# Values in full 32-bit products, with even and odd key tiles side by side in the array's columns

**Profile.** One profiled execution on the slowest core, in us unless ns is written; L12 is line 12 of the kernel. 1 busy time (PEld: TensorE's weight loads), 2 busy tenths in 40 slices (PEclk: granted clock), 3 DMA queues, 4 the chain that ended last, 5 costly groups with the idle time before them and its releaser, 6 DMA issues.

```text
span 1658.2 us, 23771 instructions; the slowest of 8 cores (1651.1 to 1658.2 us)
## 1 busy us (share of the span) xinstructions
PE 1543.5 (93%) x8988; PEld 1312.5 (79%) x8988; DVE 1032.6 (62%) x1783; ACT 935.8 (56%) x1723; POOL 559.9 (34%) x506
## 2 busy tenths in 40 slices
PE   4889898999999999999998989999999999799997
PEld 4678897775788888888877878888888777678876
DVE  6227796524576666768756347777777866644553
ACT  2237784227766666667713457777667832355552
POOL 0136672120333334334311143443444411323220
PEclk9899999999999999999999999999999999889999
DMA  3410002321000000000042100000000021300002
GB/s 118 124 39 1 1 2 100 120 61 30 20 10 10 10 10 20 11 1 1 1 140 99 48 29 10 10 18 13 11 11 1 1 80 64 99 26 26 23 10 58
DMA packets 20993, 60.83 MB, mean 37 GB/s; under 512 B 2928, under 2 KB 3952, under 8 KB 20752
## 3 DMA queue, kind: packets, MB, share of 16 engines
q1 hardware_dynamic: 17728, 51.70, 10.3%
q10 hardware_dynamic: 3152, 7.61, 1.2%
HBM read 52.22 MB, written 7.08 MB: 36 GB/s over the span
## 4 chain that ended last, share of the span: by engine, by line
PE 73%; DVE 11%; ACT 7%; issue 4%; DMA 3%; POOL 1%; SPq 0%; ACTq 0%; DVEq 0%; POOLq 0%
PE pvb L693 12%; PE ptb L663 9%; PE pjb L433 5%; PE pjb L434 5%; PE pjb L435 5%; PE scb L433 4%; PE scb L434 3%; PE scb L435 3%; PE scb L646 3%; PE scb L727 3%; PE scb L648 3%; DVE negmax L1210 3%; PE scb L647 3%; PE scb L728 3%; PE scb L729 3%
## 5 line engine op out<-in xcount | busy, mean ns | idle before, releaser
L1364 POOL TENSOR_SCALAR probs<-probs,rinv 128x1024 f32<-128x1024 f32 (+2 forms) x312 | 295.9, 950 | 541.4 <-DVE rinv L1215 540.9
L1210 DVE TENSOR_REDUCE negmax<-scb 128x1 f32<-128x1024 f32 (+2 forms) x312 | 313.4, 1005 | 183.0 <-PE scb L648 133.8
L933 ACT ACTIVATE high<-ptb 128x512 fp32r<-128x512 f32 (+2 forms) x528 | 279.5, 572 | 198.7 <-PE ptb L663 196.9
L1223 DVE TENSOR_TENSOR low<-ptb,high 128x512 fp32r<-128x512 f32 (+2 forms) x528 | 326.4, 652 | 16.8 <-ACT high L933 14.5
L940 ACT ACTIVATE probs<-scb,negmax 128x1024 f32<-128x1024 f32 (+2 forms) x312 | 294.8, 945 | 53.2 <-DVE negmax L1210 51.8
L1319 POOL TENSOR_TENSOR wlow<-wraw,whigh 128x768 fp32r<-128x768 f32 x82 | 151.3, 1845 | 467.2 <-ACT whigh L777 467.1
L663 PE MATMUL ptb<-ident,probs 128*128 128x128 f32 x1992 | 274.3, 275 | 25.7 <-DVE low L1223 25.3
L663 PEld LDWEIGHTS ptb<-ident,probs 128*128 128x128 f32 x1992 | 233.0, 141 | 69.5 <-issue 38.7
L693 PE MATMUL pvb<-high,vop 128*128 128x256 f32 (+1 forms) x983 | 250.9, 293 | 8.9 <-DVE low L1223 4.7
L693 PE MATMUL pvb<-low,vop 128*128 128x256 f32 (+1 forms) x983 | 240.1, 282 | 0.0
L693 PEld LDWEIGHTS pvb<-high,vop 128*128 128x128 f32 x983 | 187.4, 191 | 11.3 <-issue 5.6
(11 more groups left out here) (153 smaller groups left out, 2550.3 us busy)
## 6 DMA issues: line engine op xcount, KB each, us to landing
wraw<-wq_in SPq DMA_DIRECT2D x24, 384.0 KB, 3.5
wraw<-wo_in SPq DMA_DIRECT2D x24, 384.0 KB, 3.6
wraw<-wk_in SPq DMA_DIRECT2D x20, 384.0 KB, 3.1
wraw<-wv_in SPq DMA_DIRECT2D x20, 384.0 KB, 2.9
x_mid<-x ACTq DMA_DIRECT2D x12, 512.0 KB, 4.9
probs<-x_mid SPq DMA_DIRECT2D x12, 512.0 KB, 4.1
x<-xT_in SPq DMA_DIRECT2D x6, 512.0 KB, 11.0
x<-mask_in SPq DMA_DIRECT2D x1, 3072.0 KB, 20.4
```

The costliest lines, as they stand in the source:

```text
L933: act.activation(split_of(high, kind, g, cols), bank_of(kind, g, b, cols), ACT.Copy).then_inc(S["high_done"], 1)
L1210: dve.tensor_reduce(negmax[:, g % COLS:g % COLS + 1], score_of(kind, g, t), AX.X, ALU.max, negate=True).then_inc(S["max_done"], 1)
L1223: dve.tensor_tensor(split_of(low, kind, g, cols), bank_of(kind, g, b, cols), split_of(high, kind, g, cols).bitcast(F32), ALU.subtract) \
L1364: pool.tensor_scalar(prob, prob, rinv[:, g % COLS:g % COLS + 1], 1.0, ALU.mult, ALU.mult) \
```

**Timings so far.**

| | before |
|---|---|
| time, median of 3 runs | 1670.68 us (1669.94 to 1672.09) |
| the profiled execution | 1659.97 us, span 1658.2 us on the slowest core |
| PE busy (TensorE matmul) | 1543.5 us, 93% of the span |
| DVE (VectorE) / ACT (ScalarE) / POOL (GpSimd) busy | 1032.6 / 935.8 / 559.9 us |
| values, L693, PE busy | 250.9 us of `high`, 240.1 us of `low`, in `pvb`, 983 records each |
| scores into probabilities' turn, L663, PE busy | 274.3 us |
| `high` parts, L933, ACT | 528 of 572 ns, 279.5 us |
| `low` parts, L1223, DVE | 528 of 652 ns, 326.4 us |
| stretch 640 to 900 us (dense layer 1) | PE busy 254.16 of 260 us, DVE 182.23, ACT 150.26 |
| stretch 1080 to 1300 us (dense layer 2) | PE busy 208.86 of 220 us, DVE 166.46, ACT 158.60 |
| stretch 140 to 265 us (local layer 0) | PE busy 114.57 of 125 us, DVE 104.11, ACT 98.19 |

**Computes.**

```python
def layer(x):
    qkv = group_norm(x) @ w_qkv                      # all in float32
    q, k, v = split_heads(qkv)                       # 12 heads of 64
    attn = (q * 0.125) @ k.T                         # per head 1024 x 1024, (+ relative positions in layers 1, 3)
    attn = softmax(attn)                             # layer 0: only keys in a 7 x 7 window
    o = attn @ v                                     # <- the change acts here ("values")
    return x + merge_heads(o) @ w_out + b_out
```

**Patch.** The turned probabilities are no longer split: one plain 32-bit copy is made of each piece of `ptb`, by ScalarE for bank 0 (in the local layer for even tiles) and by VectorE for bank 1 (odd tiles). The values are kept as one plain 32-bit tile of 64 columns. Each product takes four query tiles at once (two in the quarter layer), moving up to 512 columns, and goes to output partitions 0 to 63 for an even key tile and 64 to 127 for an odd one. The two output halves are added as before. The lag of the turns goes from 4 to 6 and that of the values from 8 to 12 steps in the local layer, that of the values from 4 to 6 in the dense ones.

```diff
-TURN = (4, 2, 2)
-VALUE = (8, 4, 4)
+TURN = (6, 2, 2)
+VALUE = (12, 6, 4)
...
-SPLITS = (8, 4, 4)
-SPLIT_COLS = (4 * P, TOK, TOK)
+TURNED = (16, 6, 6)
+TURNED_COLS = (3 * P, TOK, TOK)
...
-        vop = sb("vop", [P, 2, QT, 2, 2, D], F32R)
+        vop = sb("vop", [P, 2, QT, 2, D])
...
-        high = sb("high", [P, 4, TOK], F32R)
-        low = sb("low", [P, 4, TOK], F32R)
+        turned = sb("turned", [P, 6, TOK])
+        rest_of = sb("rest_of", [P, 4, TOK], F32R)
...
                 def values(g):
...
-                    for kt in range(key_tiles(kind, t)[0], key_tiles(kind, t + 1)[-1] + 1):
-                        both = [i for i in range(2) if kt in key_tiles(kind, t + i)]
-                        at = key_place(kind, t, kt) * P
-                        for buf in (high, low):
-                            flat = buf[:].rearrange("p a b -> p (a b)")
...
-                            mm = pe.matmul(bank[:, 0, col + both[0] * P:col + (both[-1] + 1) * P],
-                                           vop[:, kv // 2 % 2, kt, kv % 2].rearrange("p a d -> p (a d)"), src,
-                                           start=first, stop=True, skip_group_check=True)
-                            first = False
+                    width, places = TURNED_COLS[kind], TURNED[kind]
+                    begun = [False, False]
+                    for kt in range(key_tiles(kind, t)[0], key_tiles(kind, t + group - 1)[-1] + 1):
+                        users = [j for j in range(group) if kt in key_tiles(kind, t + j)]
+
+                        runs = [[users[0]]]
+                        for j in users[1:]:
+                            if (g + j) % places:
+                                runs[-1].append(j)
                             else:
-                                src = flat[:, base + both[0] * width + at:base + both[0] * width + at + P]
+                                runs.append([j])
+                        side = kt % 2
+                        for run in runs:
...
+                            mm = pe.matmul(bank[side * D:(side + 1) * D, 0, run[0] * P:(run[-1] + 1) * P],
+                                           vop[:, kv // 2 % 2, kt, kv % 2], src,
+                                           start=not begun[side], stop=True, skip_group_check=True)
+                            begun[side] = True
...
-                def high_parts(g):
...
-                        act.activation(split_of(high, kind, g, cols), bank_of(kind, g, b, cols),
-                                       ACT.Copy).then_inc(S["high_done"], 1)
+
+                def read_turned(g):
+                    if kind == 0 and g % 2:
+                        return
...
+                    act.activation(turned_of(kind, g, cols), bank_of(kind, g, 0, cols), ACT.Copy) \
+                        .then_inc(S["read_act"], 1)
...
-                def low_parts(g):
...
-                        dve.tensor_tensor(split_of(low, kind, g, cols), bank_of(kind, g, b, cols),
-                                          split_of(high, kind, g, cols).bitcast(F32), ALU.subtract) \
-                            .then_inc(S["low_done"], 1)
+                def read_turned(g):
+                    if kind == 0 and g % 2 == 0:
+                        return
...
+                    dve.tensor_copy(turned_of(kind, g, cols), bank_of(kind, g, b, cols)).then_inc(S["read_dve"], 1)
```

More of the change, by code:

```diff
@@ L75 @@
 PAIR_DONE = ((3, 4, 5, 9, 10, 11), (1, 3, 5, 7, 9, 11))
-PAIR_STEP = ({90: 0}, {83: 0, 85: 1, 88: 2, 91: 3, 94: 4})
+PAIR_STEP = ({94: 0}, {81: 0, 84: 1, 87: 2, 90: 3, 93: 4})
 def head_at(kind, p):
@@ L93, in key_place @@
 def key_place(kind, t, kt):
-    return kt - (t - t % 2 - 1) if kind == 0 else kt
+    return kt - t + 1 if kind == 0 else kt
 class Fill:
@@ L142 @@
     "proj_ps": by_kind(12, 12, 6), "added0": by_kind(6, 6, 6), "added1": by_kind(6, 6, 0),
-    "value_ps": by_kind(*(t // 2 for t in TILES)),
+    "value_ps": by_kind(*(TILES[k] // OUT_TILES[k] for k in range(3))),
 }
@@ L148 @@
         RAISED[name] = tuple((len(blocks(layer)) - (0 if KINDS[layer] < 2 else CH)) // 2 for layer in range(LAYERS))
-for name, times in (("k_ps", 2), ("k_high", 4), ("k_low", 4), ("vt_ps", 2), ("vt_act", 2), ("v_ps", 2), ("v_high", 2),
-                    ("v_done", 2)):
+for name, times in (("k_ps", 2), ("k_high", 4), ("k_low", 4), ("vt_ps", 2), ("vt_act", 2), ("v_ps", 2), ("v_done", 2)):
     RAISED[name] = by_kind(*(times * n for n in KV))
@@ L153 @@
     RAISED[name] = by_kind(*TILES)
-for name in ("turned", "high_done", "low_done"):
-    RAISED[name] = by_kind(*(TILES[k] * BANKS[k] for k in range(3)))
+RAISED["turned"] = by_kind(*(TILES[k] * BANKS[k] for k in range(3)))
+for name in ("read_act", "read_dve"):
+    RAISED[name] = by_kind(*(TILES[k] * BANKS[k] // 2 for k in range(3)))
 AHEAD = {
@@ L161 @@
     "act": {"exp_done": 3},
-    "dve": {"low_done": 1},
+    "dve": {},
 }
@@ L199, in out_of @@
         g = s - VALUE[self.kind]
-        if g < 0 or g >= self.tiles or g % OUT_TILES[self.kind] != OUT_TILES[self.kind] - 2:
+        if g < 0 or g >= self.tiles or g % OUT_TILES[self.kind]:
             return None
@@ L273, in build @@
         rel_own_w = probs[0:D, 1, :].rearrange("p (r k) -> p r k", k=SIDE)
-        own_high = high[:].rearrange("p a b -> p (a b)")[:, 0:CH * OWN].rearrange("p (c q) -> p c q", c=CH)
-        own_low = low[:].rearrange("p a b -> p (a b)")[:, 0:CH * OWN].rearrange("p (c q) -> p c q", c=CH)
+        own_parts = rest_of[:].rearrange("p a b -> p (a b)")[:, 0:2 * CH * OWN].rearrange("p (i c q) -> p i c q", i=2, c=CH)
+        own_high, own_low = own_parts[:, 0], own_parts[:, 1]
+        turned_flat = turned[:].rearrange("p a b -> p (a b)")
         picked, own_normed = x[:, :, 0, OWN:2 * OWN], x[:, :, 0, 2 * OWN:3 * OWN]
@@ L321, in turned_cols, with turned_of @@
             return slice(b * HALF, (b + 1) * HALF)
-        def split_of(buf, kind, g, cols):
-            flat = buf[:].rearrange("p a b -> p (a b)")
-            at = (g % SPLITS[kind]) * SPLIT_COLS[kind]
-            return flat[:, at + cols.start:at + cols.stop]
+        def turned_of(kind, g, cols):
+            at = (g % TURNED[kind]) * TURNED_COLS[kind]
+            return turned_flat[:, at + cols.start:at + cols.stop]
         def bank_of(kind, g, b, cols):
@@ L336, in out_low @@
         def out_low(j):
-            return (high[:, 0], high[:, 1], low[:, 0], low[:, 1], high[:, 2], high[:, 3])[j]
+            if j < 4:
+                return rest_of[:, j]
+            return (sa, sl)[j - 4][:, 0:2].rearrange("p a b -> p (a b)")
         units = [Unit(layer) for layer in range(LAYERS)]
@@ L656, in turn @@
                         if kind == 0:
-                            pe.wait_ge(S["low_done"], u.at("low_done", g - 1))
-                        else:
-                            pe.wait_ge(S["low_done"], u.at("low_done", 2 * g - 1 + b))
+                            name = ("read_act", "read_dve")[g % 2]
+                            pe.wait_ge(S[name], u.at(name, g // 2))
+                        else:
+                            name = ("read_act", "read_dve")[b]
+                            pe.wait_ge(S[name], u.at(name, g))
                         for i, kt in enumerate(key_tiles(kind, t)):
@@ L669, in values @@
                     kv = kv_at(kind, p)
-                    pe.wait_ge(S["low_done"], u.at("low_done", (g + 2) * BANKS[kind]))
-                    i = g // OUT_TILES[kind]
+                    group = OUT_TILES[kind]
+                    i = g // group
                     bank = value_bank(kind, i)
[L673 to L677, removed]
+                    read = (g + group) * BANKS[kind] // 2
@@ L678, in values @@
+                    pe.wait_ge(S["read_act"], u.at("read_act", read))
+                    pe.wait_ge(S["read_dve"], u.at("read_dve", read))
+                    two = kind == 0 and i > OUT_BANKS0
+                    pe.wait_ge(S["o_dve"], u.at("o_dve", i - 1 if two else i))
+                    if kind == 0 and i == OUT_BANKS0 + 1:
+                        pe.wait_ge(S["k_low"], u.at("k_low", 4 * KV[kind]))
                     if t == 0 and kv % 2 == 0:
                         pe.wait_ge(S["v_done"], u.at("v_done", kv // 2 * 2 + 2))
-                    first = g % OUT_TILES[kind] == 0
@@ L681, in values @@
-                    width = SPLIT_COLS[kind]
-                    base = g % SPLITS[kind] * width
-                    col = g % OUT_TILES[kind] * P
-                    for kt in range(key_tiles(kind, t)[0], key_tiles(kind, t + 1)[-1] + 1):
-                        both = [i for i in range(2) if kt in key_tiles(kind, t + i)]
-                        at = key_place(kind, t, kt) * P
-                        for buf in (high, low):
-                            flat = buf[:].rearrange("p a b -> p (a b)")
-                            if len(both) == 2:
-                                src = flat[:, base:base + 2 * width].rearrange("p (i w) -> p i w", i=2)[:, :, at:at + P]
```

(76 more changed lines are left out.)

**Forecast.** TensorE was taken to bound the attention loops. Cheaper products (10 us dense, 8 local) and 15 us of waits back, less 1 or 2 for longer lags, made some 32 us: 1640 us, 8 in 10 within 1618 to 1668.

**After the run.** The kernel now needs 0.8% less time.

After the change the kernel takes 1657.66 us (median of 4 runs, 1654.08 to 1658.89), before it 1670.41 us (4 runs, 1669.94 to 1672.09). The ratio is 0.992 with a 95% interval of 0.9904 to 0.9937, so it is 10.5 to 16 us faster; disturbed runs are left out of every ratio here. The forecast was some 32 us.

What follows compares the result with a forecast made beforehand.

Steps and rivals of the forecast that it cites:

- the side that was called likely: Whole kernel: faster than before, chance 0.85; within 0.2% had 0.04 and slower 0.11.
- cheaper products: Values' products on TensorE: 10 us saved over 48 dense groups, 8 us over 24 local ones, quarter layer about nothing.
- fewer waits of TensorE before its turns: Attention loops: two copies at the same time replace the ScalarE-VectorE chain, giving back 15 of 25.3 us waited for low parts.
- a small cost of the longer lags: Layer ends: the longer lags take 1 or 2 us off the gain from the waits.
- The rate: Plain 32-bit products on TensorE: 0.85 ns a column for a record, 0.87 us for both records of 512 columns.
- the two halves run at the same time: Values' products: the two 64-column halves overlap, so a dense group of four costs 3.48 us instead of 3.98.
- emptying the pipe: TensorE going from full-width to half-width products and back: the pipe runs empty each time, 0.3 us for both.
- 0.3 us a group off: Local layer's values' products: 1.3 us instead of 1.92 a group, net 0.3 us for each of 24 groups, 8 us.
- the 13 or 14 of the forecast: TensorE's waits for low parts: 15 us expected back, less 1 or 2 us for longer lags at layer ends.
- The likely way to be slower: Values' products: halves not simultaneous with all 128 rows; dense 140 us more, local 17, about 1830 us; slower overall had 0.11.

Runs made afterwards that it cites:

- a kernel with the old products: The kernel before, with products of four tiles in one burst in the local layer and values' lag at 10 steps; local loop 149.2 us at full clock against 146.4.

**Why the gain was under half of what was predicted.**

The prediction was 1640 us with a range of 1618 to 1668. The time of 1657.66 us lies in the range and on the side that was called likely, but the gain is 12.8 us and not 32. The profiles show 9.7 us of it, in the four attention loops at full clock (1098.8 to 1089.1 us); the rest was not traced. The forecast had three terms: cheaper products (18 us), fewer waits of TensorE before its turns (15 us), and a small cost of the longer lags.

- **The main cause of the measured gain is that the turned tiles are read by two engines at the same time, and half as much.** With ScalarE's read and VectorE's read put one behind the other again, and nothing else, the four attention loops took 23.2 us more at full clock, and the kernel 1.013 of the time before. TensorE's waits before its turns rose from 25.6 to 43.9 us. So the new products in their larger groups, without the new reads, cost 13.5 us against before, and the reads pay for them.
- **The first step that failed was the net of the cheaper products: 18 us were forecast (10 in the dense layers, 8 in the local one) and nothing was left.** The rate was right: 0.87 us for a 512-column product (two records) was expected, and with all products on one side 16 records took 7.01 us. That the two halves run at the same time was right too: it saves 209 us. The values' own part, with the passages into and out of it, fell by 16.5 us. But the work around them, which the change does not touch, grew by 17.9 us, and the forecast had no term for it.
- **In the dense layers the passage between the kinds of product cost what was forecast, and a further 0.2 us a group was not in the sum.** A group of four tiles went from 97.3 / 24 = 4.05 us to (91.5 + 304.9 - 300.7) / 24 = 3.99 us in layer 1, where 3.48 + 0.3 = 3.78 were forecast. Products of the same length in full width instead of column groups were 0.25 to 0.30 us a group cheaper, which is about the 0.3 that was forecast for emptying the pipe. Of the further 0.2 us, 0.11 is there in full width too, where a group took (161.7 + 308.7 - 300.7) / 24 = 7.07 us (values, untouched work, and the untouched work of before) for 16 records of the forecast's 0.435 us, or 6.96. So that part is not of the column groups. The last 0.1 us was not isolated. Of the 4.2 us by which the untouched work of layer 1 grew, about half stands between the first and the second product behind a group (0.30 us on average, 0.22 before). In layer 2 it grew by 7.1 us; 1.5 of the further 2.9 stand between turns and the scores product behind them, and why was not followed. The Trainium skill, "TensorEngine Tiling (Array Packing)", Key Properties, says that a change of tiling mode drains the engine; a price of 0.25 to 0.30 us for each way there and back agrees.
- **In the local layer gathering four tiles moved the cost and did not save it.** The forecast took 0.3 us a group off, some 8 us, and expected no new waits. The loop got 3.6 us longer (146.4 to 150.0). The kernel before with its old products, four tiles in one burst instead of two pairs, already took 149.2 us: the values' part fell by 3.7 us, the work around them rose by 3.8, and TensorE waited 10.5 us before its turns for 4.9 before. Against that kernel the new products saved 1.5 us (41.0 to 39.5), and the work around them took 1.6 more (94.8 to 96.4). A likely reading of the waits is that nothing is turned while the products run, and the two turning banks are short afterwards; this was not tested by itself.
- **The second step that failed was the waits: of the 25.3 us that TensorE waited before turns for the low parts, 15 were to come back, and 4.8 did.** Its turns now wait 14.6 + 5.9 = 20.5 us for the two engines' reads and 4.8 us, almost new, for GpSimd's scaled probabilities, so the waits before turns are 25.6 us as before. By loops they fell in the dense and quarter layers (20.7 to 13.8 us) and rose by as much in the local one (4.9 to 11.8). The idle time of the loops still fell by 11.0 us, near the 13 or 14 of the forecast, but by luck: it fell at waits that the forecast didn't name. Before values' products it had waited 5.5 us for low parts, now 2.0 for reads, and 3.2 us for the output's sum (L1234), now nothing; before projections it had waited 4.8 us for VectorE's part of the values' weights, now 0.5; these weights are now one copy of VectorE and no longer split by ScalarE and VectorE in turn.
- **The longer lags were taken for a cost of 1 or 2 us, and without them there is no gain.** With turns and values of the local layer at their old lag of 4 and 8 steps, its loop took 160.9 instead of 150.0 us, which puts the four loops 1.1 us above before. A burst of four then starts one step after its last turn instead of three.
- **The likely way to be slower, halves that take turns, did not happen.** Its price was about right: 140 us more than before in the dense layers were expected, and with one side alone they took (483.1 + 451.3) - (405.9 + 378.1) = 150.4 us more.

One thing blurs single profiles. In that of the kernel after, each core ran 57 to 78 us at a granted clock of 0.81, between the levels of 1.2 and 2.4 GHz, mostly in the projections between loops; the first profile of before had none. Those stages took 529.8 us against 523.5 in the kernel with the short lags, which has the same code there, so it cost about 6 us, and not the 12.5 that its length times the missing share of the clock gives. It is not the change: a kernel with the old products had 138 to 152 us of it on four cores. This is in part why the slowest cores of the two profiles, 1658.2 and 1657.1 us, show almost no gain. The Trainium skill, "TensorE: Matmul & The Clock Gate", Part 1, tells of a peak-current limiter that takes a whole die to 13/16 of the clock once three of its cores run dense matmuls; the level agrees, but here only two of each die's four cores showed it in that kernel, and in six of the eight profiles no core did.

**What to carry to other kernels.**

Price a new product together with the work on both sides of it: one group's time is from the start of the work ahead to the second product behind, and here the work around the products grew by 17.9 us where they themselves saved 16.5. A passage that disappears at one place can come back at another, so take the sum of a whole loop and not the part that was changed. When products are gathered into larger groups, count the steps between the last input and the group, and lengthen the lag by as many as the group takes. A step that only moves data between engines can be worth more than cheaper arithmetic: look at which engines read the same piece one behind the other. And when idle time falls as forecast, look whether it fell at the wait that was named.

**What the runs showed of the hardware.**

- Two plain 32-bit products of 128 rows and 64 columns each, in different column groups, ran at the same time: 3.58 us for what took 7.01 us in one group.
- Going from full width into column groups and back cost 0.25 to 0.33 us each time, by whole loops of the four layers.
- VectorE needs for a plain copy of 512 columns out of `ptb` what it needs for the subtraction of two operands, 680 and 681 ns on average.
- At full clock the loops of the kernel before repeated to 0.3 us in two profiles, while the timed runs of the kernel after spread over 1654.08 to 1658.89 us.
